# Grouped-query attention over a paged cache: output product with the probabilities standing, new keys in row tiles, output turned by VectorE

## The chip, the cores and the metric

The kernel runs on one core of a Trainium2 chip. Its engines work from queues of their own and meet at semaphores: TensorE (PE, with its weight loads shown apart as PEld), VectorE (DVE), ScalarE (ACT), GpSimd (POOL) and SyncE (SP), which here only issues transfers. The metric is the device time of one execution in microseconds, the median of three runs.

## The reference, cut to what matters

Four residual layers are computed on x of 64 sequences x 32 tokens x 512. The first is attention: 32 query heads and 8 key heads of 128, 512 cached keys a sequence (16 pages of 32, picked by a block table) and the 32 new ones. The other three are small adapters and play no part in the change.

```python
q, k, v = x @ Wq.T, x @ Wk.T, x @ Wv.T            # heads of 128: 32, 8, 8
q, k = rope(rmsnorm(q, q_norm_w), pos), rope(rmsnorm(k, k_norm_w), pos)
k_all = concat([k_cache[block_table], k])          # 512 + 32 keys a sequence
v_all = concat([v_cache[block_table], v])
scores = einsum('bqhd,bkhd->bhqk', q, k_all) * SCALE
scores = where(valid, scores, -1e30)               # cached keys behind the length are masked
o = einsum('bhqk,bkhd->bqhd', softmax(scores), v_all)
x = x + einsum('bse,de->bsd', o.reshape(b, s, HQ * D), Wo)
x = x + lora1(x); x = x + lora2(x); x = x + lora3(x)
```

## The kernel before

Three stages follow each other, with a barrier between them. `project` makes q, k and v of all tokens and writes them to scratch in memory. `attend` is the stage that changes. `finish` multiplies by Wo and runs the adapters; it reads the attention output from scratch, chunk by chunk.

`attend` works in units: one key head of one sequence, so 8 units a sequence and 512 in all. The 4 query heads that share the key head times the 32 tokens fill the 128 rows of a unit. Each engine runs a hand-written `step(i, n)`, in which n counts 16 units (a pair of sequences), first once unrolled, then in a rolled loop of 31 rounds, then a tail. A step does the pieces of several units at fixed lags, and this order is all that sets who comes when:

- SP loads for each sequence q, the new keys, 16 pages of keys (`load_keys`), then the new values (`load_new_v`), and stores the two halves of the output (`store`).
- ACT rounds keys and queries to a high part (`split_high`, L770), takes exponentials (L779), copies turned probabilities out of PSUM (L786, L792) and copies out the output of four heads (`group_out`, L800).
- DVE makes the low part (`split_low`, L827), adds the mask to the scores and finds the row maximum in one custom instruction (`mask_scores`, L837), inverts the sum (L846) and scales the unit's probabilities by it (L851 the cached keys, L856 the new ones).
- PE computes the scores in two banks of six products in all (`score`, L884 to L886), turns the probabilities in four blocks of 128 (`turn_probs`, L900) and multiplies by the cached values in four blocks (`weigh`, L924; each f32 product is two passes in the trace). The new keys of four heads, 32 each, are packed into one block of 128 rows, turned once (L907) and multiplied four times, once for each head, over all 128 rows (`weigh_new`, L938), with zeros in `v` where a row belongs to another head.

PSUM has 8 banks of 128 x 512. Scores alternate between banks 0, 1 and banks 2, 3, so that `score` of unit u waits only for the mask of unit u - 2:

```python
wait(pe, scores_masked, u - 1)          # score of unit u
out = ps[:, 2 * par + part, 0:HALF_KEYS]
```

Turned probabilities alternate between banks 4 and 5. The output of four heads lies turned already (value dimension by query rows) in bank 6 or 7, and ACT copies it to `oT` once for each half of a sequence.

## Time and profile before

| | us |
|---|---|
| median of 3 runs (lowest, highest) | 2359.49 (2359.24, 2362.74) |
| profiled execution, its own time | 2359.61 |
| its span in the trace | 2357.8 |
| PE busy / weight loads busy | 2302.3 (98%) / 2075.9 (88%) |
| DVE / ACT / POOL busy | 1741.2 (74%) / 1646.3 (70%) / 838.8 (36%) |
| attention stage, first score product to last product | 539.0 to 1756.6 |

The busy shares are means over three stages with different limits, so the attention stage is read by itself below. Matmuls overlap: one of 0.28 us can start 0.11 us after the one ahead of it, and then busy time says less than the distance from start to start. Times in the rows are from the start of the span. An x behind a row counts the instructions merged into it.

### The profile page before, as it was taken

How to read it: one execution, taken by the hardware profiler on the slowest of the kernel's cores; microseconds unless marked ns; L12 is line 12 of the kernel's file. 1: busy time of each engine (PE TensorE's matmuls, PEld its weight loads, DVE VectorE, ACT ScalarE, POOL GpSimd, SP SyncE). 2: the span in 40 equal slices, each digit the busy share in tenths (PEclk: the TensorE clock that was granted, in tenths of full speed). 3: DMA queues.
4: the chain of work that ended last, by engine and by line, in shares of the span. 5: the costliest groups of instructions: out<-in, count | busy, mean ns of one | idle time of the engine just before them, and what ended most of it. 6: DMA issues, size and time to landing. Idle time of an engine off the chain costs nothing. (4 is left out here: it accounts for less than half of the span.)

```text
span 2357.8 us, 53963 instructions
## 1 busy us (share of the span) xinstructions
PE 2302.3 (98%) x15264; PEld 2075.9 (88%) x15264; DVE 1741.2 (74%) x3870; ACT 1646.3 (70%) x4614; POOL 838.8 (36%) x819
## 2 busy tenths in 40 slices
PE   8999999997999999999999999999988999999998
PEld 7888888887999999999999999999975777777776
DVE  5799999957998999999999999999966222222222
ACT  4888888846998999999999999999975222222222
POOL 1233333213332333333333333333314444444443
PEclk9999999998999999999999999999999999999999
DMA  5345444348998888889888888888857333333332
GB/s 201 91 136 142 117 116 134 112 141 288 351 323 292 290 296 292 298 295 294 293 288 295 294 299 297 290 293 289 298 166 238 96 98 98 98 93 102 93 94 63
DMA packets 422143, 494.26 MB, mean 210 GB/s; under 512 B 39557, under 2 KB 342709, under 8 KB 419640
## 3 DMA queue, kind: packets, MB, share of 16 engines
q1 hardware_dynamic: 376312, 346.16, 44.9%
q0 software_dynamic: 45760, 147.31, 19.3%
q8 instruction: 25, 0.41, 0.1%
q14 instruction: 46, 0.38, 0.1%
HBM read 289.90 MB, written 88.08 MB: 160 GB/s over the span
## 5 line engine op out<-in xcount | busy, mean ns | idle before, releaser
L924 PE MATMUL banks<-a_probsT,a_v 128*128 128x128 f32 x4096 | 543.3, 276 | 6.0 <-ACT a_probsT L786 4.7
L924 PEld LDWEIGHTS banks<-a_probsT,a_v 128*128 128x128 f32 x4096 | 499.6, 193 | 6.5 <-issue 4.9
L837 DVE CUSTOM_DVE_ANT_0 a_scores<-banks,a_mask 128x544 f32<-128x544 f32 x512 | 369.8, 722 | 82.7 <-PE banks L886 59.2
L733 POOL DMA_INDIRECT a_v<-in_v_rows,a_vrow_now x248 | 259.6, 1047 | 409.9 <-PE banks L924 351.7
L779 ACT ACTIVATE a_probs<-a_scores,a_nmax 128x544 f32<-128x544 f32 x512 | 387.3, 756 | 6.7 <-DVE a_nmax L837 4.6
L786 ACT COPY a_probsT<-banks 128x512 f32<-128x512 f32 x512 | 301.0, 588 | 115.1 <-PE banks L900 112.8
L884 PE MATMUL banks<-a_kqhi 128*128 128x272 f32 x1024 | 340.6, 333 | 7.2 <-DVE a_kqlo L827 7.2
L543 PE MATMUL banks<-p_wh,p_xh 128*128 128x512 f32 x768 | 300.0, 391 | 7.6 <-DVE p_wl L400 7.6
L900 PE MATMUL banks<-e_ident,a_probs 128*128 128x128 f32 x2048 | 307.2, 273 | 0.1
L1136 POOL DMA_INDIRECT f_down<-in_down,f_down_now x192 | 217.0, 1130 | 244.6 <-PE banks L1317 199.2
L543 PE MATMUL banks<-p_wh,p_xl 128*128 128x512 f32 x768 | 299.7, 390 | 0.0
L543 PE MATMUL banks<-p_wl,p_xh 128*128 128x512 f32 x768 | 299.7, 390 | 0.0
L886 PE MATMUL banks<-a_kqhi,a_kqlo 128*128 128x272 f32 x1024 | 297.9, 291 | 0.0
L885 PE MATMUL banks<-a_kqlo,a_kqhi 128*128 128x272 f32 x1024 | 296.4, 289 | 0.0
L308 POOL TENSOR_TENSOR p_rinv<-p_mean_sq,p_minus_half 128x8 f32<-128x8 f32 x80 | 134.7, 1684 | 352.3 <-DVE p_mean_sq L460 352.3
L739 POOL TENSOR_SCALAR a_mask<-e_key_pos,a_seqlen_now 128x544 f32<-128x544 f32 x62 | 134.1, 2164 | 353.4 <-DVE a_nmax L837 353.4
L1275 PE MATMUL banks<-f_woh,f_oh 128*128 128x512 f32 x512 | 227.8, 445 | 21.7 <-DVE f_wol L1243 19.2
L851 DVE TENSOR_SCALAR a_probs<-a_probs,a_rsum 128x512 f32<-128x512 f32 x512 | 247.5, 483 | 0.0
L900 PEld LDWEIGHTS banks<-e_ident,a_probs 128*128 128x128 f32 x2048 | 244.2, 140 | 0.4 <-DVE a_probs L851 0.3
L1153 ACT CAST f_oh<-f_o_raw 128x512 fp32r<-128x512 f32 x128 | 79.7, 622 | 213.3 <-PE banks L1275 206.8
L350 ACT ACTIVATE p_xstage<-banks 128x128 f32<-128x128 f32 x640 | 174.1, 320 | 77.9 <-PE banks L543 76.5
L827 DVE TENSOR_TENSOR a_kqlo<-a_kqraw,a_kqhi 128x672 fp32r<-128x672 f32 x256 | 217.8, 851 | 8.6 <-ACT a_kqhi L770 8.6
(124 smaller groups left out, 4823.1 us busy)
## 6 DMA issues: line engine op xcount, KB each, us to landing
a_kqraw<-a_kcache SPq DMA_DIRECT2D x448, 128.0 KB
e_first_keys<-a_kcache SPq DMA_DIRECT2D x432, 128.0 KB
q_scratch<-p_xstage SPq DMA_DIRECT2D x128, 256.0 KB, 2.8
o_scratch<-a_oT SPq DMA_DIRECT2D x128, 256.0 KB, 5.6
f_o_raw<-o_scratch SPq DMA_DIRECT2D x128, 256.0 KB
e_first_keys<-q_scratch SPq DMA_DIRECT2D x32, 512.0 KB
a_kqraw<-q_scratch SPq DMA_DIRECT2D x32, 512.0 KB
p_wraw<-in_w_all SPq DMA_DIRECT2D x11, 1024.0 KB, 5.6
```

The source lines that it names most:

```text
L543: last = pe.matmul(ps[:, n % BANKS, :], x_part[:, t // X_TILES, kt, cols], w_part[:, c, kt, :], start=(kt == 0 and x_part is xh and w_part ...
L733: pool.indirect_dma_start(v[:, par, j, :], None, a["v_rows"], bass.IndirectOffsetOnAxis(ap=rows[:, j:j + 1], axis=0)).then_inc(v_loaded[pa ...
L779: act.activation(probs[:, n % SLOTS, :], scores[:, par, :], ACT.Exp, bias=nmax[:, par:par + 1], scale=-1.0, accum_out=sums[:, n % 4:n % 4 ...
L786: act.copy(probsT[:, par, :, :].rearrange("k j q -> k (j q)"), ps[:, turn_bank(n), :])\
L837: dve.tensor_tensor_reduce(scores[:, par, :].rearrange("q (a k) -> q a k", a=2), ps[:, 2 * par:2 * par + 2, 0:HALF_KEYS], mask[:, (n // HK ...
L851: dve.tensor_scalar(probs[:, n % SLOTS, 0:CACHED], probs[:, n % SLOTS, 0:CACHED], rsum[:, n % 4:n % 4 + 1], None, ALU.mult).then_inc(probs ...
L884: pe.matmul(out, kqhi[:, slot, q_cols], kqhi[:, slot, keys], start=True, stop=False)
L885: pe.matmul(out, kqhi[:, slot, q_cols], kqlo[:, slot, keys], start=False, stop=False)
L886: last = pe.matmul(out, kqlo[:, slot, q_cols], kqhi[:, slot, keys], start=False, stop=True)
L900: last = pe.transpose(ps[:, turn_bank(n), P * j:P * j + P], probs[:, n % SLOTS, P * j:P * j + P], ident[:, :])
L924: last = pe.matmul(ps[:, OUT_BANK + half, P * place:P * place + P], v[:, b_par, j, D * (n % HK):D * (n % HK) + D], probsT[:, par, j, :], s ...
L1275: last = pe.matmul(ps[:, par, :], o_part[:, c % 2, h, :], w_part[:, QUARTER * c + h, :], start=(c == 0 and h == 0 and o_part is oh and w_p ...
```

## The change

- `weigh` swaps its operands: the turned probabilities are the weights now and the values stream. The output of a head then lies untransposed (query rows by value dimension). Head h of the first half lies in bank 4 + h, columns 0 to 127, that of the second half beside it, so a sequence fills the four banks 4 to 7 and is finished as a whole.
- The probabilities aren't scaled any more. DVE instead multiplies the finished output by the inverse sums (`normalize`, twice a sequence, two banks each, 128 x 512 out of PSUM), and turns it in 32 x 32 blocks (`turn_out`, twice a sequence, 128 x 512). ACT's copy of the output is gone. The row order of Wo is changed to fit.
- The new keys' probabilities of four heads are copied together once a group (`gather_new`), with one reciprocal for the four sums.
- `weigh_new` runs once a sequence. It multiplies only the 32 rows of a head by that head's 32 new values, which lie in a buffer of their own (`v_new`): 8 products of 32 rows instead of 8 of 128. The zero fill of `v` at the start of the stage goes.
- Four banks for the output leave two for the scores: every unit's scores lie in banks 0 and 1, and `score` of unit u waits for the mask of unit u - 1. The masked scores are written into the probabilities' buffer, which has 8 slots instead of 4.
- SP issues the store of the first half of sequence b - 2 amid the pages of b + 1, that of the second half right behind these pages, and then the new values.

```diff
-        OUT_BANK = 6
-        def turn_bank(n, new=False):
-            return 4 + (n + n // HALF_HEADS + new) % 2
+        OUT_BANK = 4
+        OUT_LAG = (7, 9)
+        TURN_LAG = (11, 13)
+        def turn_bank(n):
+            return 2 + n % 2
@@ SP
                 for j in range(NPP):
-                    if j == 3 * NPP // 4 and not is_number(b, 0, 1):
-                        store(b - 2, 0)
+                    if j == 3 * NPP // 4 and not is_number(b, 0, 1, 2):
+                        store(b - 3, 0)
...
+                if not is_number(b, 0, 1):
+                    store(b - 2, 1)
...
-                if not is_number(b, 0):
-                    store(b - 1, 1)
@@ ACT
-                act.copy(oT[:, half, :], ps[:, OUT_BANK + half, :]).then_inc(oT_ready, 1)
@@ DVE
                 wait_all(dve, dve_passed, (qk_done, u + 1), (mask_ready, 2 * i + n // HK + 1),
-                         (probs_ready, u - 1))
-                dve.tensor_tensor_reduce(scores[:, par, :].rearrange("q (a k) -> q a k", a=2),
-                                         ps[:, 2 * par:2 * par + 2, 0:HALF_KEYS],
+                         (probs_ready, u - 1), (probs_turned, u - SLOTS + 1),
+                         (new_gathered, (PAIR // HALF_HEADS) * i + n // HALF_HEADS - 1))
+                dve.tensor_tensor_reduce(probs[:, n % SLOTS, :].rearrange("q (a k) -> q a k", a=2),
+                                         ps[:, 0:2, 0:HALF_KEYS],
...
+            def gather_new(i, n):
+                dve.wait_ge(probs_ready, u + 1)
+                wait(dve, new_turned, group - 1)
+                dve.tensor_copy(probs_new[:, g_par, :, :], probs[:, first:first + HALF_HEADS, CACHED:KEYS])\
+                   .then_inc(new_gathered, 1)
+                dve.reciprocal(rsum[:, (n // HK) % 2, g_par, :], sums[:, first:first + HALF_HEADS]).then_inc(rsum_ready, 1)
+            def normalize(i, n, side):
+                dve.wait_ge(seq_done, b + 1)
+                dve.wait_ge(rsum_ready, HALVES * (b + 1))
+                wait(dve, oT_ready, HALVES * b)
+                dve.tensor_tensor(o_out[:, :, places, :].rearrange("q f h d -> q h f d"),
+                                  ps[:, OUT_BANK + 2 * side:OUT_BANK + 2 * side + 2, 0:HALVES * D]
...
+            def turn_out(i, n, half):
+                dve.wait_ge(normalized, 2 * (b + 1))
+                wait(dve, o_stored[half], 16 * b)
+                dve.transpose(oT[:, half, :], o_out[:, half, :, :].rearrange("q h d -> q (h d)"))\
+                   .then_inc(oT_ready, 1)
             def step(i, n):
-                if there(i, n - 4):
-                    invert_sum(i, n - 4)
+                for lag, part in ((OUT_LAG, normalize), (TURN_LAG, turn_out)):
+                    for k, late in enumerate(lag):
+                        if (n - late) % HK == HK - 1 and there(i, n - late):
+                            part(i, n - late, k)
                 if there(i, n - 3):
                     mask_scores(i, n - 3)
-                if there(i, n - 4):
-                    scale(i, n - 4)
                 if there(i, n - 1):
                     split_low(i, n - 1)
+                if last_of_group(n - 4) and there(i, n - 4):
+                    gather_new(i, n - 4)
@@ PE
-                wait(pe, scores_masked, u - 1)
+                wait(pe, scores_masked, u)
...
-                    out = ps[:, 2 * par + part, 0:HALF_KEYS]
+                    out = ps[:, part, 0:HALF_KEYS]
...
+                if n % HK in (0, 2):
+                    wait(pe, normalized, 2 * (2 * i + n // HK) - 1 + (n % HK) // 2)
...
-                    last = pe.matmul(ps[:, OUT_BANK + half, P * place:P * place + P],
-                                     v[:, b_par, j, D * (n % HK):D * (n % HK) + D], probsT[:, par, j, :],
+                    last = pe.matmul(ps[:, OUT_BANK + n % HALF_HEADS, out_cols(half)], probsT[:, par, j, :],
+                                     v[:, b_par, j, D * (n % HK):D * (n % HK) + D],
...
+                for half in range(HALVES):
+                    pe.wait_ge(probsT_new_ready, HALVES * b + half + 1)
+                    for h in range(HALF_HEADS):
+                        rows = slice(SEQ * h, SEQ * h + SEQ)
+                        last = pe.matmul(ps[:, OUT_BANK + h, out_cols(half)], probsT_new[rows, half, :],
+                                         v_new[rows, b_par, half, :], start=False, stop=(half == HALVES - 1))
+                last.then_inc(seq_done, 1)
```

On PE, in the rolled loop, the end of the step that scores the third unit of a sequence and the start of the next one stand like this before (a_probs_new and a_probsT_new are the new keys' probabilities of four heads, packed and turned):

```order
L907 MATMUL banks<-e_ident,a_probs_new 128x128 [waits a_probsT_ready,a_new_scaled]
L924 MATMUL banks<-a_probsT,a_v 128x128 [waits a_probsT_ready]
L924 MATMUL banks<-a_probsT,a_v 128x128 x3
L878 REGISTER_ALU
L884 MATMUL banks<-a_kqhi 128x272 [waits a_scores_masked,a_kq_lo_ready]
```

And in the changed kernel, at the same place:

```order
L920 MATMUL banks<-e_ident,a_probs_new 128x128 [waits a_probsT_ready,a_new_gathered]
L932 MATMUL banks<-a_v,a_probsT 128x128 [waits a_probsT_ready]
L932 MATMUL banks<-a_v,a_probsT 128x128 x3
L940 REGISTER_ALU
L942 ISA [waits a_v_new_loaded1]
L945 MATMUL banks<-a_v_new,a_probsT_new 128x128 [waits a_probsT_new_ready]
L945 MATMUL banks<-a_v_new,a_probsT_new 128x128 x3
L942 REGISTER_ALU
L945 MATMUL banks<-a_v_new,a_probsT_new 128x128 [waits a_probsT_new_ready]
L945 MATMUL banks<-a_v_new,a_probsT_new 128x128 x3
L893 REGISTER_ALU
L899 MATMUL banks<-a_kqhi 128x272 [waits a_scores_masked,a_kq_lo_ready]
```

All 8 products with the new values now stand together in this one step, ahead of the next scores; before, two stood at the end of each of four steps.

On DVE, in the rolled loop, a step before (the custom instruction L837 is the mask with the row maximum):

```order
L837 ISA a_scores,a_nmax<-banks,a_mask 128x544 [waits a_probs_ready,a_qk_done,a_mask_ready]
L837 ISA a_nmax 128x1
L851 TENSOR_SCALAR a_probs<-a_probs,a_rsum 128x512 [waits a_rsum_ready]
L856 TENSOR_SCALAR a_probs_new<-a_probs,a_rsum 128x32
L826 REGISTER_ALU
L827 TENSOR_TENSOR a_kqlo<-e_first_keys,a_kqhi 128x672 [waits a_kq_hi_ready]
L846 RECIPROCAL a_rsum<-a_sums 128x1 [waits a_probs_ready]
```

In the changed kernel, from the mask of the first unit of a sequence to that of the second:

```order
L66 REGISTER_ALU [waits a_qk_done]
L66 REGISTER_ALU [waits a_probs_ready,a_mask_ready]
L66 REGISTER_ALU [waits a_probs_turned]
L832 ISA a_probs,a_nmax<-banks,a_mask 128x544 [waits a_new_gathered]
L832 ISA a_nmax 128x1
L820 REGISTER_ALU
L821 TENSOR_TENSOR a_kqlo<-e_first_keys,a_kqhi 128x672 [waits a_kq_hi_ready]
L844 COPY a_probs_new<-a_probs 128x128 [waits a_new_turned,a_probs_ready]
L847 RECIPROCAL a_rsum<-a_sums 128x4
L866 STREAM_TRANSPOSE a_oT<-a_o_out 128x512 [waits a_o_stored1,a_normalized]
L66 REGISTER_ALU [waits a_probs_ready,a_mask_ready,a_qk_done]
L832 ISA a_probs,a_nmax<-banks,a_mask 128x544 [waits a_probs_turned,a_new_gathered]
```

The two scalings are gone from between mask and low part. Here the gathering copy, a reciprocal and a turn stand between the low part and the next mask instead, and the mask's waits are spread over several register instructions behind the one on a_qk_done.

At another place, ahead of the mask of the sixth unit of the loop's first sequence, the second `normalize` stands behind the same two instructions:

```order
L844 COPY a_probs_new<-a_probs 128x128 [waits a_new_turned,a_probs_ready]
L847 RECIPROCAL a_rsum<-a_sums 128x4
L855 TENSOR_TENSOR a_o_out<-banks,a_rsum 128x2x2x128 [waits a_oT_ready,a_rsum_ready,a_seq_done]
L832 ISA a_probs,a_nmax<-banks,a_mask 128x544 [waits a_probs_turned,a_new_gathered,a_probs_ready,a_qk_done,a_mask_ready]
```

There, one instruction carries all waits of the mask.

## Rows read from the trace of the kernel before

**Rows 1.** Busy time by stretch: us, PE, PEld, DVE, ACT, POOL, clock, DMA share, GB/s.

```profile
1000.00:1400.00 400.00, 400.00 (x3461) 400.00 (x3460) 372.35 (x1026) 362.26 (x769) 142.22 (x148) 1.00 0.89 295
```

**Rows 2.** Waits between 700 and 1600 us: total, times, longest.

```profile
ACT a_kqhi L770 <- DMA a_kqraw<-a_kcache: 6.2, 1, 6.2
PE banks L924 <- ACT a_probsT L786: 4.7, 1, 4.7
```

**Rows 3.** Timeline of TensorE, three units: start, us, engine, line, idle before.

```profile
1208.51 0.19 PEld L884 LDWEIGHTS banks<-a_kqhi 128*128 128x128 f32 x1
1208.54 0.37 PE L884 MATMUL banks<-a_kqhi 128*128 128x272 f32 x1
...
1209.25 0.29 PE L886 MATMUL banks<-a_kqhi,a_kqlo 128*128 128x272 f32 x1
...
1209.70 0.97 PEld L924 LDWEIGHTS banks<-a_probsT,a_v 128*128 128x128 f32 x8
...
1210.62 0.37 PE L884 MATMUL banks<-a_kqhi 128*128 128x272 f32 x1
...
1212.82 0.37 PE L884 MATMUL banks<-a_kqhi 128*128 128x272 f32 x1
...
1215.37 0.37 PE L884 MATMUL banks<-a_kqhi 128*128 128x272 f32 x1
```

**Rows 4.** Timeline, a mask that waited for the last score product.

```profile
1199.88 0.29 PE L886 MATMUL banks<-a_kqhi,a_kqlo 128*128 128x272 f32 x1
...
1200.39 0.72 DVE L837 CUSTOM_DVE_ANT_0 a_scores<-banks,a_mask 128x544 f32<-128x544 f32 x1 [0.41 <-PE banks L886]
```

**Rows 5.** Timeline, the same where a register instruction carries the wait.

```profile
1733.78 0.29 PE L886 MATMUL banks<-a_kqhi,a_kqlo 128*128 128x272 f32 x1
...
1734.37 0.72 DVE L837 CUSTOM_DVE_ANT_0 a_scores<-banks,a_mask 128x544 f32<-128x544 f32 x1 [0.49 <-PE banks L886]
```

**Rows 6.** Timeline of VectorE over one unit.

```profile
1207.23 0.72 DVE L837 CUSTOM_DVE_ANT_0 a_scores<-banks,a_mask 128x544 f32<-128x544 f32 x1 [0.28 <-PE banks L886]
...
1207.88 0.08 DVE L837 DVE_READ_ACCUMULATOR2_ANT a_nmax<- 128x1 f32 x1
...
1208.88 0.84 DVE L827 TENSOR_TENSOR a_kqlo<-a_kqraw,a_kqhi 128x672 fp32r<-128x672 f32 x1
1209.65 0.15 DVE L846 RECIPROCAL a_rsum<-a_sums 128x1 f32<-128x1 f32 x1
```

**Rows 7.** Timeline, TensorE waiting for ScalarE.

```profile
717.89 0.58 ACT L786 COPY a_probsT<-banks 128x512 f32<-128x512 f32 x1
...
718.58 0.29 PEld L924 LDWEIGHTS banks<-a_probsT,a_v 128*128 128x128 f32 x1 [4.92 <-issue]
```

**Rows 8.** Instructions by line, 700 to 1600 us: busy us, mean ns, idle before.

```profile
L851 DVE TENSOR_SCALAR a_probs<-a_probs,a_rsum 128x512 f32<-128x512 f32 x382 | 184.7, 484 | 0.0
...
L938 PE MATMUL banks<-a_probsT_new,a_v 128*128 128x128 f32 x764 | 117.0, 276 | 0.0
...
L800 ACT COPY a_oT<-banks 128x512 f32<-128x512 f32 x95 | 53.8, 566 | 0.0
```

**Rows 9.** A block turn in the first stage; a product out of PSUM in the last.

```profile
L499 DVE STREAM_TRANSPOSE p_xstage<-p_rotated 128x1024 f32<-128x1024 f32 x80 | 98.7, 1234 | 0.0
...
2335.21 0.69 DVE L1256 TENSOR_TENSOR f_x_now<-f_x_in,banks 128x512 f32<-128x512 f32 x1 [2.07 <-PE banks L1275]
```

**Rows 10.** Timeline of SyncE's issues amid one sequence's pages.

```profile
1205.76 7.84 SPq L666 DMA_DIRECT2D e_first_keys<-a_kcache  x12
1213.87 0.36 SPq L682 DMA_DIRECT2D o_scratch<-a_oT  x1
```

**Rows 11.** Timeline, the stage's start and the start of the next.

```profile
558.60 0.75 ACT L770 CAST a_kqhi<-a_kqraw 128x672 fp32r<-128x672 f32 x1 [4.49 <-DMA a_kqraw<-in_k_cacheT]
...
559.79 1.19 PE L938 MATMUL banks<-a_probsT_new,a_v 128*128 128x128 f32 x4 [4.11 <-DMA a_v<-v_scratch]
...
1768.47 0.77 PE L1275 MATMUL banks<-f_woh,f_oh 128*128 128x512 f32 x1 [11.87 <-DVE f_wol L1243]
```

More of the change, by code:

```diff
@@ L719, in _ @@
             sequence(BATCH - 1, 1, kcache)
-            for half in range(HALVES):
-                store(BATCH - 1, half)
+            for b in (BATCH - 2, BATCH - 1):
+                for half in range(HALVES):
+                    store(b, half)
             for half in range(HALVES):
@@ L787, in turned_out, with new_turned_out @@
                    .then_inc(probsT_ready, 1)
-                if n % HALF_HEADS == HALF_HEADS - 1:
-                    group, g_par = (PAIR // HALF_HEADS) * i + n // HALF_HEADS, (n // HALF_HEADS) % 2
-                    act.wait_ge(new_turned, group + 1)
-                    wait(act, group_done, group - 1)
-                    act.copy(probsT_new[:, g_par, :], ps[:, turn_bank(n, True), 0:P]).then_inc(probsT_new_ready, 1)
-            def group_out(i, n):
-                group, half = (PAIR // HALF_HEADS) * i + n // HALF_HEADS, (n // HALF_HEADS) % HALVES
-                wait(act, o_stored[half], 16 * (2 * i + n // HK))
-                act.wait_ge(group_done, group + 1)
-                act.copy(oT[:, half, :], ps[:, OUT_BANK + half, :]).then_inc(oT_ready, 1)
+            def new_turned_out(i, n):
+                group, g_par = (PAIR // HALF_HEADS) * i + n // HALF_HEADS, (n // HALF_HEADS) % 2
+                act.wait_ge(new_turned, group + 1)
+                wait(act, seq_done, 2 * i + n // HK)
+                act.copy(probsT_new[:, g_par, :], ps[:, NEW_BANK, 0:P]).then_inc(probsT_new_ready, 1)
             def step(i, n):
+                if (n - 6) % HALF_HEADS == HALF_HEADS - 1 and there(i, n - 6):
+                    new_turned_out(i, n - 6)
                 if there(i, n - 5):
@@ L806, in step @@
                     exponentials(i, n - 3)
-                if there(i, n - 8) and (n - 8) % HALF_HEADS == HALF_HEADS - 1:
-                    group_out(i, n - 8)
                 if there(i, n):
                     split_high(i, n)
-            over_units(act, step, 8)
+            over_units(act, step, 6)
         @block.vector
@@ L889, in turn_probs @@
             def turn_probs(i, n):
-                u, par = PAIR * i + n, n % 2
-                pe.wait_ge(probs_scaled, u + 1)
-                group, place = (PAIR // HALF_HEADS) * i + n // HALF_HEADS, n % HALF_HEADS
-                if place == 1:
-                    wait(pe, probsT_new_ready, group)
-                else:
-                    wait(pe, probsT_ready, u if place == 0 else u - 1)
+                u = PAIR * i + n
+                pe.wait_ge(probs_ready, u + 1)
+                wait(pe, probsT_ready, u - 1)
+                if turn_bank(n) == NEW_BANK:
+                    wait(pe, probsT_new_ready, (PAIR // HALF_HEADS) * i + n // HALF_HEADS)
                 for j in range(GATHERS):
@@ L947, in step @@
                     turn_probs(i, n - 2)
+                if (n - 3) % HALF_HEADS == HALF_HEADS - 1 and there(i, n - 3):
+                    turn_new(i, n - 3)
                 if there(i, n - 3):
                     weigh(i, n - 3)
[L951 to L956 removed]
+                if (n - 3) % HK == HK - 1 and there(i, n - 3):
+                    weigh_new(i, n - 3)
+            over_units(pe, step, 3)
 def finish(nc, ps, a, scratch, out):
```

108 lines of the change are left out of this document (43 added, 65 removed).

## The prediction

> **What bounds the kernel now.** I read the busy time by stretch first: in the attention stage TensorE is busy all the time, at full clock, the DMA engines 0.89 of it, DVE 372 and ACT 362 of 400 us [rows 1]. The list of waits then says that TensorE's idle time there is one gap of 4.7 us in 900 [rows 2]. So the stage lasts as long as TensorE's products, from start to start, and the change is worth what it does to that distance.
>
> The timeline gives the distances [rows 3]. A plain unit (six score products, four turns, eight passes with the values) takes 2.08 us, from 1208.54 to 1210.62. A unit that also turns the packed new keys takes 2.20. One with two products (four passes) for the new keys takes 2.55, so four passes cost 0.46, about 0.11 each. Two of each four units have these passes: 2.08 + 2.20 + 2 x 2.55 = 9.38, or 18.75 a sequence, and 64 of them make 1200 of the stage's 1218 us.
>
> **The change, part by part.** I work out one sequence, since all repeat 64 times.
>
> *Work that hides.* DVE loses eight scalings of 0.48 us and as many small ones, ACT two copies of 0.57 [rows 8]. Neither engine bounds the stage, so this saves nothing by itself. The operand swap in the product with the cached values keeps four blocks of 128 x 128 x 128; I take its 0.11 us a pass as it is.
>
> *The new keys' product.* Before, 16 passes cost 16 x 0.114 = 1.82 us a sequence [rows 3, 8]. The same 16 passes now use 32 rows each. No row shows such a product. From above: no pass runs beside another and the array empties ahead of the group and behind it. A pass lasts 0.276 and the next starts 0.11 behind it [rows 8, 3], so emptying costs 0.16 twice: 1.82 + 0.33 = 2.15. From below: four heads run side by side without any emptying, 4 x 0.114 = 0.46. In between: heads overlap, but the two passes of one head use the same rows and follow each other, so the second pass of one head runs beside the first of the next; 16 passes take 9 places, 1.02, and with the emptying 1.35. I take 1.35, a gain of 0.47. The Trainium skill, TensorEngine Tiling (Array Packing), section Key Properties, says that tiles load weights and multiply in parallel, and that a change of tiling mode drains the engine; by its full factor of four with two drains the group would cost 0.46 + 0.33 = 0.79. No row of this trace shows either, so it moves the chances below, not the bounds.
>
> *One pair of score banks.* This is the part that costs. The scores of unit u + 1 now wait for the mask of unit u. The chain, from the first weight load of a unit's scores: to the last score product 1209.25 - 1208.51 = 0.74 [rows 3]; to the start of a mask that waits for it 0.51 [rows 4]; the mask's maximum is out 0.65 + 0.08 = 0.73 later [rows 6]; from the end of another engine's instruction to TensorE's next weight load 718.58 - 718.47 = 0.11 [rows 7]. Sum: 2.09 to 2.10. The plain unit's own work is 2.08, so this chain alone costs 0.02 where nothing is late, but all slack is gone: what delays a mask now delays TensorE.
>
> Three things delay it.
>
> First, register instructions. The mask now has five waits on counts instead of three, and in the rolled loop some of them stand behind the wait for the scores. One such instruction cost 0.59 - 0.51 = 0.08 [rows 5, 4]. By the order of the instructions the loop has, behind that wait, four more for the first unit of its first sequence, three for the first of the second, two for one unit and one for five; some of these lie where DVE is late anyhow. At 0.085 each, on units that nothing else delays: first sequence 0.34 + 0.02 in the first unit; second sequence 0.26 + 0.02 in the first, 0.10 each in the fifth and the last, 0.08 in the seventh.
>
> Second, DVE's new work between the low part and the mask. From a mask's start to the low part 0.65, from that to the next operation 0.77 [rows 6]. The gathering copy (128 columns, well below the 0.48 of 512, rows 8; I take 0.29) occupies DVE for 0.21, the reciprocal 0.07. A turn of 512 columns takes 0.68 by the 1.23 of 1024 less a fixed part, a `normalize` 0.69, the row of a product of this size out of PSUM [rows 9]; each occupies DVE for 0.61 since successive ones overlap by 0.08. A turn or normalize alone gives 0.65 + 0.77 + 0.61 = 2.03 from mask to mask and hides in 2.10. Behind gathering copy and reciprocal it is 2.31. That is so for the second turn, in the second unit of each sequence: + 0.23.
>
> Third, the second `normalize`. It stands ahead of the sixth unit's mask, behind low part, copy and reciprocal. The fifth mask starts 1.25 behind its unit's first weight load (0.74 + 0.51); the normalize 1.70 later (0.65 + 0.77 + 0.28), at 2.95, is through at 3.64 and TensorE can go on at 3.75. The product of the third unit's values, which needs its bank, would start 1.19 into the sixth unit (1209.70 - 1208.51) [rows 3], at 2.10 + 1.19 = 3.29. TensorE waits 0.46: + 0.46. The first `normalize` starts when the sequence is done, has the time of the emptied array, and is through before its bank is wanted.
>
> Sum in units one to eight, first sequence of the loop: 2.44, 2.31, 2.20 + 1.35, 2.10, 2.10, 2.54, 2.20, 2.10 = 19.34; second: 2.36, 2.31, 2.20 + 1.35, 2.10, 2.18, 2.54, 2.28, 2.18 = 19.50. The mean is 19.42, against 18.75: + 0.67, of which the new keys' product is - 0.47 and the mask chain + 1.14. Over 62 sequences + 41.5; the first two, without register instructions, + 0.9 together.
>
> *Stores, start and end.* SP issues 12 pages in 7.84 us [rows 10]. Page loads start when the previous sequence's low parts are through; the first half to be stored is turned two units later, 4.7 us, the second after 9.4, while the store behind 12 pages comes after 9 and the one behind 16 after 12. So neither holds SP up, and the new values are asked for no later than before. Cover gone, a held store would delay four pages; their slack is what shows as no wait for keys after the single one of 6.2 [rows 2]. It came in the first sequences, where the key cache is still loaded; eight slower sequences give it 5 us more, so TensorE's 4.7 behind it go: - 4.7. The zero fill and an early wait of 4.1 for new values vanish, but the keys were 4.49 late at the same place [rows 11]: - 0.4. At the end two normalizes and two turns (2.6) replace a copy of 0.57 ahead of the last store, in the 11.87 us before the next stage [rows 11]: + 2.
>
> The profiled execution took 2359.61: + 42.4 - 4.7 - 0.4 + 2 = 2399. It lies 0.1 from the median, so I forecast 2399.
>
> **The rivals.**
> - *Four heads side by side.* One mechanism decides the sign: the new keys' product. The mask chain's + 1.14 a sequence is paid back when the group falls from 1.82 to 0.68 or less. At 0.46, nothing emptied, a sequence gains 0.22: 2359.6 - 14 - 3 = 2343, faster. With emptying, 0.79, it loses 0.11: 2364. For it: the eight products go to different rows and, in each half, to different banks. Against it: each is two passes on the same rows.
> - *No overlap.* The group at 2.15 makes a sequence 20.22: + 1.47 x 64 - 3 = 2451. For it: the passes' 0.11 may be the time to load weights, which these rows don't tell from the product's.
> - *The mask chain hides.* If the maximum reached TensorE sooner, or DVE's new operations ran shorter, all units kept to their own work and the sequence took 18.75 - 0.47: 2359.6 - 30 - 3 = 2327. Against it: four rows add up to 2.10 with nothing late.
> - *The stage follows another engine.* DVE's sum, 8 x 1.42 + 0.56 + 4 x 0.61 = 14.4 a sequence, and ACT's 362 of 400 less two copies leave both room. If keys came late instead, it would show as ACT waiting for pages; at a slower pace the DMA share falls. It adds nothing to the range.
>
> **How the numbers follow.** Forecast (2380 to 2425) 0.56; side by side 0.18, two thirds of it faster; no overlap 0.16; the chain hides 0.10. A measurement of this kernel can tell a change of about 0.2% (4.7 us) from none. Faster: 0.12 + 0.10 = 0.22; same 0.07; slower 0.71. The range is 2343 to 2440: it takes in the first rival and most of the way to no overlap, and leaves out 2 in 10; the forecast's own range is 2380 to 2425.
>
> **What would show it.** A new line of TensorE's waits, scores behind DVE's maximum, some 20 to 40 us in all, and values behind `normalize` L855, some 64 times 0.4. From first score product to first score product: never under 2.10; 2.3 in the second unit, 2.5 in the sixth. The third unit gives the new keys' product: its distance less 2.20, 0.5 to 2.2. The forecast is wrong if that is under 0.7, or if the distances stay at 2.08. VectorE's busy share falls and the clock stays at its upper level, 2.4 GHz: no wait is longer than half a microsecond.

## The result

The changed kernel took 2356.11 us (median of 20 runs, 2354.32 to 2358.23), the kernel before beside it 2361.14 (20 runs, 2358.86 to 2365.22). The ratio is 0.9977, interval 0.997 to 0.9984: faster by 0.23%, where 2399 and slower had been forecast. The profiled execution took 2357.1 (span 2355.3), 2.5 less than the one of before, so the traces show half of the 5.0 us between the medians.

The busy time by stretch of the kernel after (us, PE, PEld, DVE, ACT, POOL, clock, DMA share, GB/s) answers to [rows 1]:

```profile
1000.00:1400.00 400.00, 397.39 (x3468) 382.24 (x3467) 317.59 (x686) 354.32 (x730) 148.78 (x148) 1.00 0.89 295
```

VectorE fell from 372 to 318 us, ScalarE from 362 to 354, and neither fall shows in the time. TensorE now has small gaps, at the upper clock level as before. Its number of products in the stretch rose from 3461 to 3468 (the whole trace has 15264 of them, as before): the pace is 0.2% higher.

The list of waits from 700 to 1600 us, kernel after (engine, line, releaser: us in total, times, longest), answers to [rows 2]:

```profile
DVE a_probs L832 <- PE banks L901: 112.6, 191, 0.9
DVE a_probs L832 <- PE banks L911: 40.1, 46, 0.9
DVE a_o_out L855 <- PE banks L945: 26.3, 48, 0.6
PEld banks L932 <- DVE a_o_out L855: 14.8, 48, 0.4
PEld banks L899 <- issue: 9.8, 46, 0.2
ACT a_kqhi L773 <- DMA a_kqraw<-a_kcache: 6.3, 1, 6.3
PE banks L911 <- ACT a_probsT_new L796: 4.8, 1, 4.8
```

Both waits that the prediction had foreseen are there. TensorE's weight loads for the values wait 48 times for `normalize` (14.8 us, 0.31 each), and the scores wait 46 times, 9.8 us in all. The profile puts this down to "issue" (L899), but in the timeline such a weight load starts 0.12 behind the end of the mask's maximum, where the prediction's chain has 0.11. The wait for keys that was to vanish is still there, 6.3 us long, and with it TensorE's gap of 4.8.

TensorE, kernel after, timeline over the third unit of a sequence, from its first weight load to the fourth unit's, answers to [rows 3]:

```profile
1211.50 0.19 PEld L899 LDWEIGHTS banks<-a_kqhi 128*128 128x128 f32 x1
...
1212.81 0.97 PEld L932 LDWEIGHTS banks<-a_v,a_probsT 128*128 128x128 f32 x8
...
1213.90 0.54 PEld L945 LDWEIGHTS banks<-a_v_new,a_probsT_new 32*128 32x128 f32 x16
...
1214.56 0.19 PEld L899 LDWEIGHTS banks<-a_kqhi 128*128 128x128 f32 x1
```

The third unit takes 1214.56 - 1211.50 = 3.06. All 16 passes with the new values fit between 1213.90 and 1214.56, while 16 full passes had cost 1.82.

I measured the distance from one unit's first weight load of scores to the next over the whole stage, and took the median for each of the eight places of a sequence (the loop unrolls two sequences, first / second):

| unit | 1 | 2 | 3 | 4 | 5 | 6 | 7 | 8 | sum |
|---|---|---|---|---|---|---|---|---|---|
| before, both | 2.08 | 2.20 | 2.55 | 2.54 | 2.08 | 2.20 | 2.55 | 2.54 | 18.73 |
| after, first | 2.40 | 2.22 | 3.05 | 2.11 | 2.10 | 2.40 | 2.19 | 2.11 | 18.6 |
| after, second | 2.35 | 2.22 | 3.05 | 2.10 | 2.16 | 2.42 | 2.28 | 2.19 | 18.8 |
| forecast, first | 2.44 | 2.31 | 3.55 | 2.10 | 2.10 | 2.54 | 2.20 | 2.10 | 19.34 |
| forecast, second | 2.36 | 2.31 | 3.55 | 2.10 | 2.18 | 2.54 | 2.28 | 2.18 | 19.50 |

The sums of two sequences are 37.47 before and 37.34 after. Units 1, 4, 5, 7 and 8 came as forecast, within 0.04. Unit 3 is 0.50 shorter than forecast, unit 2 is 0.09 and unit 6 0.12 to 0.14 shorter. The new keys' group takes 3.05 - 2.20 = 0.85, a gain of 0.97 a sequence; 18.73 - 1.82 = 16.91 against 18.67 - 0.85 = 17.82 leaves 0.91 for the mask chain. The change is the difference of two terms of nearly one microsecond each, and the prediction had the smaller loss and much the larger gain wrong.

### The profile page after: what moved, and what is told of

The parts are those of the page before. It is cut to its first block and busy times, and to the rows that moved or that the text cites. A ratio compares the mean times of both kernels' runs of the same rounds, so it can differ in the third digit from the quotient of the medians.

```text
span 2355.3 us, 52937 instructions
## 1 busy us (share of the span) xinstructions
PE 2292.9 (97%) x15264; PEld 2020.8 (86%) x15264; DVE 1574.7 (67%) x2845; ACT 1618.3 (69%) x4486; POOL 855.0 (36%) x819
## 5 line engine op out<-in xcount | busy, mean ns | idle before, releaser
L932 PE MATMUL banks<-a_v,a_probsT 128*128 128x128 f32 x4096 | 549.9, 277 | 4.5 <-DMA a_v<-in_v_rows,e_vrow 0.2
L932 PEld LDWEIGHTS banks<-a_v,a_probsT 128*128 128x128 f32 x4096 | 499.9, 192 | 19.7 <-DVE a_o_out L855 19.3
L832 DVE CUSTOM_DVE_ANT_0 a_probs<-banks,a_mask 128x544 f32<-128x544 f32 x512 | 368.2, 719 | 219.2 <-PE banks L901 156.8
L781 ACT ACTIVATE a_probs<-a_probs,a_nmax 128x544 f32<-128x544 f32 x512 | 386.4, 755 | 26.1 <-DVE a_nmax L832 16.6
L736 POOL DMA_INDIRECT a_v<-in_v_rows,a_vrow_now x248 | 254.4, 1026 | 386.1 <-PE banks L932 327.5
L899 PE MATMUL banks<-a_kqhi 128*128 128x272 f32 x1024 | 338.4, 331 | 10.6 <-DVE a_kqlo L821 5.0
L742 POOL TENSOR_SCALAR a_mask<-e_key_pos,a_seqlen_now 128x544 f32<-128x544 f32 x62 | 157.1, 2533 | 356.8 <-DVE a_nmax L832 356.8
L899 PEld LDWEIGHTS banks<-a_kqhi 128*128 128x128 f32 x1024 | 193.6, 189 | 33.8 <-issue 21.8
```

The costliest lines, as they stand in the source:

```text
L736: pool.indirect_dma_start(v[:, par, j, :], None, a["v_rows"], bass.IndirectOffsetOnAxis(ap=rows[:, j:j + 1], axis=0)).then_inc(v_loaded[pa ...
L781: act.activation(probs[:, n % SLOTS, :], probs[:, n % SLOTS, :], ACT.Exp, bias=nmax[:, par:par + 1], scale=-1.0, accum_out=sums[:, n % SLO ...
L832: dve.tensor_tensor_reduce(probs[:, n % SLOTS, :].rearrange("q (a k) -> q a k", a=2), ps[:, 0:2, 0:HALF_KEYS], mask[:, (n // HK) % 2, :].r ...
L899: pe.matmul(out, kqhi[:, slot, q_cols], kqhi[:, slot, keys], start=True, stop=False)
L932: last = pe.matmul(ps[:, OUT_BANK + n % HALF_HEADS, out_cols(half)], probsT[:, par, j, :], v[:, b_par, j, D * (n % HK):D * (n % HK) + D], ...
```

## The experiments

### How the new keys' passes share the array

In the kernel after, the four heads stand on four groups of 32 rows. Two kernels take this away. In the first all heads use rows 0 to 31 (the output is then not that of each head's own values):

```diff
-                        rows = slice(SEQ * h, SEQ * h + SEQ)
+                        rows = slice(0, SEQ)
```

> The changed kernel, but all eight products with the new keys' values take rows 0 to 31 of both operands (head 0's, for every head): still 32 rows each, never in different rows. In the changed kernel the third unit of a sequence takes 3.05 us, 2.20 without this group: the group costs 0.85 for 16 passes. Theory (four heads run side by side because their rows differ): side by side is gone, 16 passes follow each other at 0.114, plus emptying: the group costs 2.0 to 2.2, the third unit 4.2 to 4.4, the kernel 2356 + 64 x 1.25 = 2436 (2425 to 2445). Rival (a product of 32 rows is short by itself): nothing changes, third unit 3.05, 2356.

Measured: 2438.26, ratio 1.0325 (1.0308 to 1.0342), inside what was expected of side by side. In the second each product takes all 128 rows, as before the change (each head's sum then holds the other heads' share too):

```diff
-                 probsT_new[rows, half, :], v_new[rows, b_par, half, :]
+                 probsT_new[:, half, :], v_new[:, b_par, half, :]
```

> The changed kernel with the row tiling undone alone: the eight products take all 128 rows (so each head also adds the other heads' share). Theory: 16 passes at 0.114 without emptying, group 1.82, third unit 4.02, kernel 2356 + 64 x 0.97 = 2418 (2412 to 2424): that is what one pair of score banks and four output banks cost by themselves, 57 to 62 over the kernel before. Rival (the gain comes from VectorE's and ScalarE's lighter load, the tiling is worth little): third unit near 3, 2356 to 2370.

Measured: 2416.39, ratio 1.0237 (1.0219 to 1.0254), again as expected, so VectorE's and ScalarE's lighter load is not what gains.

The timeline of TensorE with all heads on one row group:

```profile
1213.78 1.86 PEld L945 LDWEIGHTS banks<-a_v_new,a_probsT_new 32*128 32x128 f32 x16
1215.76 0.19 PEld L899 LDWEIGHTS banks<-a_kqhi 128*128 128x128 f32 x1
```

Its third unit takes 4.37, so the group costs 2.17. The same group with all 128 rows, with the weight loads ahead of it:

```profile
1203.09 0.97 PEld L932 LDWEIGHTS banks<-a_v,a_probsT 128*128 128x128 f32 x8
1203.98 1.87 PEld L945 LDWEIGHTS banks<-a_v_new,a_probsT_new 128*128 128x128 f32 x16
1205.77 0.19 PEld L899 LDWEIGHTS banks<-a_kqhi 128*128 128x128 f32 x1
```

With 128 rows the unit takes 3.98 and the group 1.78. The difference, 0.39, is what the array loses by going to products of 32 rows and back. The kernel after shows it from both sides. By the single starts, the last of its eight weight loads for the values starts at 1213.59 and the first of L945 at 1213.90: 0.31 behind, where those before had followed at 0.11. The last weight load of L945 starts at 1214.25 and the next L899 at 1214.56, again 0.31 behind. That is 0.20 more than usual on each side. With 128 rows both steps are 0.11, with the same waits at the same places, so the waits are not the reason.

Less this 0.39, the group takes 0.85 - 0.39 = 0.46 on four row groups and 1.78 on one: a factor of 3.9. By their single starts, the 16 products of the trace come in four bundles of four. The starts in a bundle are about 7 ns apart, and the bundles start 0.21, 0.33 and 0.44 behind the first. The trace doesn't name the rows of a product. But on one row group the weight loads follow each other at 0.11, so four that start 7 ns apart must lie on four row groups: each bundle holds one pass of each head. A head's second pass then does not lie beside another head's first, and 16 passes take four places. In each half the four heads also write to four different banks, and no run here tells what one bank would do. The Trainium skill, TensorEngine Tiling (Array Packing), section Key Properties, says that tiles load weights and multiply in parallel and that a change of mode drains the engine; this trace agrees with both, at a factor of 3.9 and 0.39 us for there and back.

The second kernel also says what the rest of the change costs. Without the gain it is 55 us slower than before: 64 x 0.91 = 58, less the 64 x 0.04 of its shorter group.

### One pair of banks alone

In the kernel before, only the scores' banks were changed, so that each unit waits for the mask of the unit just before:

```diff
-                                         ps[:, 2 * par:2 * par + 2, 0:HALF_KEYS],
+                                         ps[:, 0:2, 0:HALF_KEYS],
...
-                wait(pe, scores_masked, u - 1)
+                wait(pe, scores_masked, u)
...
-                    out = ps[:, 2 * par + part, 0:HALF_KEYS]
+                    out = ps[:, part, 0:HALF_KEYS]
```

> The kernel before with one part of the change alone: the scores of every unit in banks 0 and 1, so that its first product waits for the mask of the unit just before. Everything else (new keys by `L938` one head after the other, four turns a sequence, lags) stands. Theory (the chain from last score to first score costs 2.10 and only binds where a unit has less to do than that): the units were 2.08, 2.20, 2.55, 2.54, so only the first of four is under it, plus what register instructions and pieces behind other work of VectorE (transposes and sums) add: 10 to 30 us over before, 2371 to 2391. Rival (one pair of banks costs by itself what the rows on 128 keys showed, +55): 2411 to 2421.

Measured: 2368.29 against 2361.00, ratio 1.003 (1.0019 to 1.0042). Both expectations missed, the first by little: +7.3, where at least 10 was expected. The units are 2.20, 2.19, 2.53, 2.54, 2.10, 2.19, 2.53, 2.54. So in the loop's sequences the first lost 0.12, the fifth 0.02 and, in every second sequence, the sixth 0.05. One pair of banks costs 0.1 us a sequence alone, since six of the eight units have 2.20 or 2.55 of work of their own and cover the chain of 2.10. In the changed kernel the new keys' product stands in one unit, so that six of eight have only 2.08 of their own, and more stands ahead of the masks on VectorE. The next runs tell the parts of these other 0.8 us.

### The waits of the mask

The mask waits for five counts. Here the four that are long met are closed first, and the scores' alone stands last:

```diff
-                wait_all(dve, dve_passed, (qk_done, u + 1), (mask_ready, 2 * i + n // HK + 1),
+                wait_all(dve, dve_passed, (mask_ready, 2 * i + n // HK + 1),
                          (probs_ready, u - 1), (probs_turned, u - SLOTS + 1),
                          (new_gathered, (PAIR // HALF_HEADS) * i + n // HALF_HEADS - 1))
+                wait_all(dve, dve_passed, (qk_done, u + 1))
```

> The changed kernel with the mask's other four waits closed ahead of the wait for the scores, so that one instruction stands between the scores and the mask in every unit. Theory (register instructions behind that wait delay the mask and so the next scores): units one and nine of the pair fall from 2.40 and 2.34 to 2.10, thirteen, fifteen and sixteen by 0.05 to 0.1: 0.78 a pair, 31 pairs, 24 us less, 2332 (2328 to 2338). Rival (those units are long because VectorE is busy or a loop turns round there): nothing changes, 2356.

Measured: 2341.91, ratio 0.9922 (0.9905 to 0.9938): 19.5 under before and 14 under the changed kernel, but 24 less had been expected (2328 to 2338). The units are 2.09, 2.20, 3.04, 2.09, 2.08, 2.38, 2.20, 2.09, and only the second and sixth are still longer than their own work. Sequences take 18.17 instead of 18.67, so register instructions cost 0.49 a sequence, for which the prediction's figures sum to 0.44 (0.34 and 0.54, mean). But 0.49 x 62 is 30 us, and 14 came. The waits from 700 to 1600 us of this kernel say where the rest went:

```profile
ACT a_kqhi L773 <- DMA a_kqraw<-a_kcache: 27.2, 13, 6.4
```

ScalarE waits for the cached keys, once before and 13 times now. The list of sequence times shows it too: three of four take 18.17, nearly every fourth 18.5 to 20.7. From the tenth sequence on the mean is 18.46 (before 18.74, after 18.70).

### `normalize` one unit after the other

```diff
-        OUT_LAG = (7, 9)
+        OUT_LAG = (7, 8)
```

> The changed kernel with the second normalize one unit earlier (lag 8 instead of 9), ahead of the gathering copy instead of behind it. Theory (in the sixth unit the product with the values waits for the bank that normalize frees): the sixth unit falls from 2.42 to 2.10 and the fifth stays at 2.10 to 2.16, since one VectorE operation of 0.6 fits ahead of a mask: 64 x 0.31 = 20 us less, 2336 (2332 to 2342), and the waits of the weight loads for a_o_out vanish. Rival (that unit is long because of the mask behind copy, reciprocal and normalize, not the bank): the mask moves with it, the fifth unit lengthens, and 0 to 10 us are won.

Measured: 2348.79, ratio 0.9946 (0.993 to 0.9963). That is 7.3 under the changed kernel, where 20 was expected: a number in the rival's range (0 to 10), but not by the rival's mechanism, since the fifth unit did not lengthen. The wait of L932 for `normalize` is gone from the list, and the sixth unit of the loop's first sequence fell from 2.40 to 2.11; that of the second did not fall (2.44 beside 2.42). With the waits reordered but `normalize` left alone it is 2.38 in both. So in the second sequence two things each hold the sixth unit, the bank and the mask's register instructions, and taking one away shows nothing. The next kernel takes away both.

### All three moves

Waits reordered, `normalize` at 8, and the second turn a unit earlier:

```diff
-        OUT_LAG = (7, 9)
-        TURN_LAG = (11, 13)
+        OUT_LAG = (7, 8)
+        TURN_LAG = (11, 12)
```

> The changed kernel with three moves of the mask chain together: the other four waits of the mask closed ahead of the wait for the scores, `normalize` at (7, 8) units of lag, the turns at (11, 12). In the run of the first move alone every fourth sequence took 18.5 to 19.6 us and the others 18.17, with ScalarE waiting for the cached keys (L773, 27.2 us in 13 waits from 700 to 1600) in the long ones. Theory (the keys' transfers set an average of 18.46 us a sequence by now): the sequences that don't wait fall to about 17.9, those that wait become longer, the mean stays at 18.46; the time is that of the first move alone, 2341 (2336 to 2346). Rival (the chain alone sets it, and the moves add up): 0.28 less a sequence, 54 sequences, so 2326 (2320 to 2331).

Measured: 2359.16 (2345.33 to 2369.52, but for one of ten runs that took 3682.26 at a mean granted clock of 0.57), ratio 0.9985 (0.9965 to 1.0004): no difference from before, and worse than the first move alone, which neither theory had said. The units are all at their own work now: 2.09, 2.09, 3.06, 2.08, 2.09, 2.09, 2.20, 2.09, and a sequence that has its keys takes 17.77. This also bears out the two holds of the sixth unit. That closes the account of the mask chain: 0.49 for register instructions, 18.17 - 17.77 = 0.40 for the second turn (0.11) and `normalize` (0.29), and 0.02 left. The mean, though, is 18.85, because every fourth sequence takes 19.9 to 23.5 and some behind them up to 19.5. One of these stalls, by stretch (us, PE, PEld, DVE, ACT, POOL, clock, DMA share, GB/s):

```profile
1369.56:1382.95 13.39, 13.39 (x127) 13.15 (x126) 10.53 (x24) 10.78 (x23) 5.32 (x7) 1.00 0.80 257
1382.95:1390.96 8.01, 3.60 (x23) 3.42 (x21) 2.73 (x7) 3.44 (x8) 0.35 (x1) 0.80 1.06 362
1390.96:1394.74 3.78, 3.78 (x19) 3.78 (x19) 2.58 (x7) 2.32 (x5) 2.21 (x1) 0.52 0.86 289
1394.74:1399.00 4.26, 4.26 (x39) 4.26 (x38) 2.44 (x6) 3.38 (x9) 0.00 (x0) 1.00 0.46 159
```

and what ScalarE does in it:

```profile
1387.52 0.75 ACT L773 CAST a_kqhi<-a_kqraw 128x672 fp32r<-128x672 f32 x1 [5.82 <-DMA a_kqraw<-a_kcache]
```

The keys are 5.8 us late. TensorE stands still for over 4 us of the second stretch while the DMA engines are full, and the granted clock then is 0.52, near the lower of its two levels, 1.2 GHz: the unit from 1390.96 to 1394.74 takes 3.78 instead of 2.09. So a late transfer can cost more than its wait. Over the loop, from 750 to 1740 us, this kernel and the one with the first move alone have:

```profile
750.00:1740.00 990.00, 954.72 (x8515) 938.69 (x8514) 784.75 (x1681) 840.99 (x1785) 380.46 (x362) 0.98 0.87 289
750.00:1740.00 990.00, 976.17 (x8678) 944.47 (x8676) 787.82 (x1711) 862.44 (x1815) 381.50 (x362) 1.00 0.88 292
```

The gaps of the first move alone are short (no key wait over 3.2 us there), and its clock stays at the upper level. All three moves leave TensorE 21 us less busy, and 0.02 of 990 us in clock is worth another 20 us, an estimate. Against that stand 54 x 0.40 = 22 us of shorter units: 19 us lost on balance, 17 measured. So the kernel with shorter units lost through longer waits for keys and, about as much, through the clock behind them. The rule in the Trainium skill, TensorE: Matmul & The Clock Gate, section What's actually happening, that the clock gate halves the clock after idle time, is what this trace shows.

### Are the keys' bytes the reason?

The first move, and all three, with the copies of cached keys halved (heads 4 to 7 then work on keys of an earlier sequence, and their output is not that of their own):

```diff
-                    sp.dma_start(kqraw[par][:, j, :, :], source[:, bass.ds(at, 1), :, :])\
+                    copied = slice(0, HK // 2) if source is kcache else slice(0, HK)
+                    sp.dma_start(kqraw[par][:, j, copied, :], source[:, bass.ds(at, 1), copied, :])\
```

> The first move alone (the other four waits closed ahead of the wait for the scores), and from the ninth sequence on the pages' copies of cached keys bring only heads 0 to 3 (64 KB a page instead of 128); the other heads work on keys that an earlier sequence left, so this part of the computation is left out. All instructions of the compute engines stand as they were. Theory (the keys' transfers gave back what the shorter chain had gained): no wait of L773 for the keys past the ninth sequence, all sequences at 18.17, so 54 times (18.46 - 18.17) = 16 us less than with whole copies: 2326 (2322 to 2331). Rival (the gain was lost in the engines' own order): 2342 as before (2338 to 2345).

Measured: 2332.08, ratio 0.988 (0.9859 to 0.9901), between what the two expectations had.

> The three moves together with the same halved copies of cached keys (heads 0 to 3 alone from the ninth sequence on; the other heads work on keys that an earlier sequence left, so this part is left out). Theory (chain alone sets it once the transfers have room): second unit 2.20 or less, sixth 2.10 instead of 2.38 in both sequences of a pair if the order of waits was what kept it late in the second, so about 17.9 a sequence: 2326 - 54 x 0.28 = 2311 (2304 to 2318). Rival (the sixth unit is held by what stands behind `normalize` on VectorE itself): 18.17 in every second sequence, 2318 to 2326.

Measured: 2321.03, ratio 0.9832 (0.9815 to 0.9848). The number lies in the rival's range, but the rival's mechanism didn't come: the sixth unit is 2.09 in both sequences. The DMA share from 700 to 1600 us falls from 0.90 to 0.76. The means of the sequences, from the tenth on, fall from 18.46 to 18.30 and from 18.85 to 18.24, not to 18.17 and 17.77; ScalarE still waits for keys, 18.7 us in 13 waits and 34.7 in 15. So 10 us and 38 us of what was given back were a matter of these bytes. Half of them and all other transfers still run, so these runs don't tell whether the rest is bytes too.

### Is SyncE the reason?

SyncE's issues in the changed kernel, one sequence:

```profile
1203.28 0.36 SPq L662 DMA_DIRECT2D e_first_keys<-q_scratch  x1
...
1204.33 7.89 SPq L671 DMA_DIRECT2D e_first_keys<-a_kcache  x12
1212.52 0.37 SPq L686 DMA_DIRECT2D o_scratch<-a_oT  x1
1213.04 2.45 SPq L671 DMA_DIRECT2D e_first_keys<-a_kcache  x4
```

It issues a page in 0.66 us and spends 12.2 us from the first issue to the last page's, 1203.28 to 1215.49. In the run of all three moves it waited for the buffer to come free in only 22 sequences of the 48 from 700 to 1600 us:

```profile
SPq L662 <- DVE a_kqlo L821: 40.2, 22, 3.1
```

So it seemed to be late in the others. (The changed kernel, whose keys are not late from the tenth sequence on, has 24 such waits, 39.4 us, so this count alone says little.) Its four loads of new values, 3.0 us of issuing, were moved from ahead of the keys' load to behind its fourth page:

```diff
                 for j in range(NPP):
+                    if j == NPP // 4 and not is_number(b, 0, 1, 2):
+                        load_new_v(b - 1, 1 - par)
...
-                if not is_number(b, 0, BATCH - 1):
-                    load_new_v(b + 1, 1 - par)
+                if is_number(b, BATCH - 1):
+                    load_new_v(b, par)
```

> The first move alone (the other four waits closed ahead of the wait for the scores), and on SP the four loads of a sequence's new values moved from ahead of the next keys' load to behind its fourth page, so that SP comes to the next keys 3.0 us of issuing, and the wait for the end of a sequence, earlier. Theory (part of the keys' lateness is SP arriving late at the load: in the run of all three moves L662 waited for its buffer in only 22 of 48 sequences, so in 26 it came after the buffer was free): the waits of L773 for keys shrink from 27 us to under 10 in 700 to 1600, and the mean sequence falls from 18.46 towards 18.17, so 2341.9 minus up to 16: 2329 (2325 to 2336). Rival (the transfers' bytes alone set it): no difference from the first move alone, 2342 (2338 to 2345).

> The three moves together (waits closed ahead, `normalize` at 8, turn at 12) with the same later place of the new values' loads on SP. Theory: sequences of 17.77 where no keys are late; with the keys' load starting 3 us earlier the mean falls from 18.85 to between 17.8 and 18.3, so 2359 minus 30 to 57: 2315 (2302 to 2330). Rival (bytes alone): 2359 (2350 to 2365).

Measured: 2459.82, ratio 1.0429 (1.0409 to 1.0448), and 2456.37, ratio 1.0397 (1.038 to 1.0414). Both theories of both runs fell, by about 100 to 140 us. The waits from 700 to 1600 us of the first of the two:

```profile
ACT a_kqhi L775 <- DMA a_kqraw<-a_kcache: 108.1, 22, 7.9
DVE a_kqlo L823 <- ACT a_kqhi L775: 92.4, 22, 7.2
PEld banks L914 <- issue: 77.4, 22, 6.5
```

and SyncE's own:

```profile
SPq L662 <- DVE a_kqlo L823: 121.9, 43, 5.6
```

and its issues over one sequence:

```profile
1204.66 0.35 SPq L662 DMA_DIRECT2D e_first_keys<-q_scratch  x1
1205.20 0.35 SPq L665 DMA_DIRECT2D e_first_keys<-k_scratch  x1
1205.72 2.49 SPq L673 DMA_DIRECT2D e_first_keys<-a_kcache  x4
1208.41 2.97 SPq L682 DMA_DIRECT2D a_v_new<-v_scratch  x4
1211.60 5.12 SPq L673 DMA_DIRECT2D e_first_keys<-a_kcache  x8
1217.00 0.37 SPq L688 DMA_DIRECT2D o_scratch<-a_oT  x1
1217.53 2.46 SPq L673 DMA_DIRECT2D e_first_keys<-a_kcache  x4
```

SP now waits for the buffer in every sequence, 2.8 us on the mean: it is there in time, and that does not help. No engine waits for the new values, whose place was changed. The reading that fits is that the stretch counts from the moment the buffer is free to the last page, which has become 3.1 us longer, 1204.66 to 1219.99 instead of 12.2. There are two buffers, so this stretch and the transfers' own time must fit into one sequence. At 18.7 a sequence they do, without a wait from the tenth sequence on; at 18.17 and 12.2 us of issues they miss in about one of four sequences, at 15.3 in every second. The clock from 700 to 1600 us was 0.95:

```profile
700.00:1600.00 900.00, 824.48 (x7022) 797.93 (x7020) 640.19 (x1388) 701.18 (x1474) 319.75 (x306) 0.95 0.79 267
```

So the slack that the prediction named as a cover ("a held store would delay four pages; their slack is what shows as no wait for keys") is under a microsecond: it was gone when the sequences became half a microsecond shorter. The version that follows from this, the amid-pages store moved out of the stretch and the new values left behind it, wasn't tried, so this reading is argued and not shown. The fastest kernel here that computes everything is the changed one with its waits reordered, 2341.91, 0.8% under the kernel before. It is not explained why the late ones are every fourth sequence.

## Why the prediction was wrong

- *What bounds the kernel now.* Right: the stage follows the distances from first weight load to first weight load, and the stage's length moved with them: sequences by 0.04 on the mean (18.74 to 18.70, from the tenth on).
- *Work that hides.* Right: VectorE lost 54 us of 400 and nothing came of it.
- *The new keys' product.* This is the step that failed. The group was bounded rightly (0.46 to 2.15) and its two parts were right in kind, passes of four heads that share the array, and an emptying each side (0.16 taken, 0.20 measured). The step from there, "the second pass of one head runs beside the first of the next; 16 passes take 9 places, 1.02", was mis-sized: they take four places, 0.46. The group costs 0.85, not 1.35, and gains 0.97, not 0.47. That is 32 us over 64 sequences, three quarters of the miss of 43.
- *One pair of score banks.* The chain of 2.10 and the register instructions came as worked out (0.49 against 0.44). The second turn was to cost 0.23 and cost 0.11 to 0.13: the gathering copy and the reciprocal ahead of it occupy VectorE for 0.13 and 0.09 instead of 0.21 and 0.07. The second `normalize` was to cost 0.46 and cost 0.29 to 0.31. Together 1.14 was forecast and 0.91 measured: 15 us.

The timeline of VectorE in a second unit of the kernel after shows the copy and the reciprocal:

```profile
1209.86 0.22 DVE L844 COPY a_probs_new<-a_probs 128x128 f32<-128x128 f32 x1
...
1209.99 0.17 DVE L847 RECIPROCAL a_rsum<-a_sums 128x4 f32<-128x4 f32 x1
...
1210.08 0.68 DVE L866 STREAM_TRANSPOSE a_oT<-a_o_out 128x512 f32<-128x512 f32 x1
...
1210.68 0.69 DVE L832 CUSTOM_DVE_ANT_0 a_probs<-banks,a_mask 128x544 f32<-128x544 f32 x1
```

and the timeline of TensorE and VectorE from a fifth unit's start on, the `normalize` and the values that wait for it:

```profile
1216.69 0.36 PE L899 MATMUL banks<-a_kqhi 128*128 128x272 f32 x1
...
1218.84 0.36 PE L899 MATMUL banks<-a_kqhi 128*128 128x272 f32 x1
...
1219.64 0.65 DVE L855 TENSOR_TENSOR a_o_out<-banks,a_rsum 128x512 f32<-128x512 f32 x1
...
1220.31 0.72 DVE L832 CUSTOM_DVE_ANT_0 a_probs<-banks,a_mask 128x544 f32<-128x544 f32 x1
1220.34 0.97 PEld L932 LDWEIGHTS banks<-a_v,a_probsT 128*128 128x128 f32 x8 [0.31 <-DVE a_o_out L855]
```

Counted from the fifth unit's first weight load at 1216.66 (0.03 ahead of the first line), the `normalize` starts at 2.98 (forecast 2.95) and ends at 3.63 (3.64), as worked out. But the values follow 0.05 behind it, at 3.68 instead of 3.75, and without it they would have begun at 1220.34 - 0.31 - 1216.66 = 3.37, not 3.29, since the fifth unit took 2.15 here and the values come 1.22 into the sixth: 0.31 of waiting instead of 0.46.

- *Stores, start and end.* The 4.7 us of the single key wait were to vanish because eight slower sequences would give the load 5 us more. The sequences weren't slower, and the wait stayed. But the step fails by itself too. In the two kernels of the first experiment the sequences were 1.3 and 0.9 longer than before, and ScalarE still waited 4.3 and 4.5 us at this place, where it had waited 6.2. So eight slower sequences take about 2 us off the wait and not all of it. At the start the first unit came 1.0 earlier (537.95, before 538.99), where 0.4 had been forecast; at the end 0.4 were lost instead of 2 (608.9 us from the last unit's start to the end, before 608.6).

Together, in the forecast's own sum: 2359.6 - 64 x 0.06 - 1.0 + 0.4 = 2355, and the profiled execution took 2357.1. The sum leaves out that the second and the tenth sequence took 0.9 longer each than before (19.6 and 20.0, before 18.7 and 19.1); why is open.

Of the rivals, *four heads side by side* was the one that came, in the form with the emptying (0.79 named, 0.85 measured), for which the prediction worked out 2364. It had put the point where the sign changes at 0.68, from its own too dear mask chain; with the measured chain the sign changes at 0.91. So the bar named at the end ("wrong if that is under 0.7") did not catch it: the group measured 0.85, and the forecast's range of 2380 to 2425 was missed all the same. That this rival's number came within 8 us is in part luck, since its mask chain was 0.23 a sequence too dear. The range of 2343 to 2440 holds the time; the chances (0.22 for faster) were on the wrong side. The sentence on the Trainium skill had given the better price, and the argument that a head's two passes use the same rows, which is true, was carried to a conclusion (nine places) that supposes an order of passes no row had shown. The traces show the other order.

## What to carry to other kernels

Where small products on different row groups, and here into different banks, follow each other on TensorE, price them as running fully side by side, plus an emptying at each side of the group (0.2 us each here), and keep serial pricing for the rival. A change that trades one gain against many small delays needs each delay as a term with its own measured length, because the sign hangs on a few tenths of a microsecond. Before shortening a stage further, measure the slack of what feeds it: here half a microsecond of shorter sequences used up the keys' slack, and the longest of the late transfers cost their wait and then a unit at half clock.

## What the runs showed of the hardware

- Sixteen passes of 32 rows, four heads of four passes each, took 0.46 us beside 1.78 on one row group, their starts about 7 ns apart in bundles of four. Going to 32 rows and back cost 0.39 us.
- A wait on a count that is long met is not free where it stands behind the wait that ends last. Closing four of them ahead of it brought 0.49 us a sequence of 8 masks.
- After 4.4 us of standstill TensorE's granted clock was 0.52 in the unit that followed, which took 3.78 instead of 2.09 us.
- Three microseconds of issuing on SyncE, moved into the stretch between a buffer's coming free and its last page, cost 118 us of 2342.
